# A quantiser without its two small scale operations, and LayerNorm shifts made on another engine

## The chip, the cores and the metric

One Trainium2 chip, one of its cores. The metric is device time in microseconds (us) of one execution of the kernel. The engines are TensorE (PE, its weight loads PEld), VectorE (DVE), ScalarE (ACT), GpSimd (POOL) and SyncE (SP, which issues DMAs).

## What is computed

Eight sequences x of 512 tokens by 128 features go through a block of three residual parts: half a quantised feed-forward, attention, half a quantised feed-forward, each on a LayerNorm of its input.

```python
def ffn(lhs, rhs):                                   # rhs [128, 128]
    lhs_scale = maximum(max(abs(lhs), axis=2), 1e-12) / 127   # one per token
    rhs_scale = maximum(max(abs(rhs), axis=0), 1e-12) / 127   # one per column
    q_lhs, q_rhs = round(lhs / lhs_scale), round(rhs / rhs_scale)   # int8
    return (q_lhs @ q_rhs) * lhs_scale * rhs_scale

x = x + 0.5 * ffn(layernorm(x), rhs)
x = x + attention(layernorm(x), Wq, bq, Wk, bk, Wv, bv, Wo, bo, nrope_freq)
x = x + 0.5 * ffn(layernorm(x), rhs)
```

Attention has 2 heads of 64, half of each rotated by position, and an exact softmax with the row maximum. LayerNorm is (x - mean) / sqrt(var + 1e-5), without weights.

## The kernel before

A sequence is held as a tile of 128 partitions by 4 row groups (NT = 4) of 128 features. The work on one sequence is cut into stages, and a step s runs each stage on another sequence: A, the first feed-forward, on sequence s+3; L, the LayerNorm of attention, on s+2; B, the projections, rotation and operands, on s+1; C, scores, softmax and values, on s; D, the output projection, on s-1; E, the last feed-forward, on s-2. Steps -3 to 0 are written out by hand as a prologue, `step(1)` follows, steps 2 to 4 are a hardware loop, 5 to 8 are written out again, and `last_ffn` ends the kernel. All stages run in steps 2 to 4 only. Each engine has its own order of instructions, written by hand, and the engines wait for one another on semaphores.

LayerNorm goes over three engines. VectorE's `statistics` makes mean and variance of four row groups (`f_mv`, `f_var`, or `a_mv`, `a_var`). GpSimd's `layernorm_rstd` (line 368) raises the variance to the power -0.5 (`f_rstd`, `a_rstd`). VectorE's `shift` (line 696) makes -mean x rstd (`f_shift`, `a_shift`), four elements a partition, and ScalarE's `normal_rows` (line 473) writes the normalised rows with it as the bias (`f_xn`, `a_xn`). `f_` tiles hold slots 0 to 3 for stage A and 4 to 7 for stage E. `shift_a` stands between the row maxima of the second head, `shift_l` and `shift_e` in the tail of VectorE's step, the one before `dequantise_a`, the other between `dequantise_a` and `dequantise_e`.

The quantiser is `row_scales` and `quantise` (lines 752 to 776) on VectorE: the greatest absolute value of each row (`f_amax`), then `f_scale` = max(f_amax, 1e-12) / 127, its reciprocal `f_inv`, its half `f_half`, then the rows times `f_inv` (`f_xs`) and rounded to bf16 (`f_q`). In steps 2 to 4 it takes both stages at once, 8 row groups. TensorE transposes `f_q` (line 1069) and multiplies, and `dequantise` (line 799) makes `f_y` of the product, `f_half` and `rhs_scale`. After `quantise`, VectorE's step goes on with `normalise` of the first head, the addition of the attention output to X (line 848), the statistics of L and E, and the two `dequantise`.

GpSimd's step, in order: the addition of `c_out` to X (line 388), `rstd_a`, the rotation of q and of k (lines 319 to 323), `low_part` of q (writes `q_lo`, line 333) and of k (writes `k_hl`, line 337), `rstd_l`, `rstd_e`, and the additions of `f_y` to X (lines 347 and 342). In the prologue VectorE takes the rotation and the low part of k of sequence 0 itself.

Of the kernel before, what the change touches and what calls it, by code (L numbers as in the profile page):

```python
# [22 lines left out]
def macaron_block(nc, x_d, wq_d, bq_d, wk_d, bk_d, wv_d, bv_d, wo_d, bo_d, freq_d, rhs_d, out_d):  # L23
# [29 lines left out]
    with ctx:  # L53
# [297 lines left out]
        def _(pool):  # L351
# [16 lines left out]
            def layernorm_rstd(rstd, var, n0, n1, var_ok, rstd_ok, xn_ok, count):  # L368
# [76 lines left out]
        def _(act):  # L445
# [27 lines left out]
            def normal_rows(b, xn, sh, rstd, o, shifted, xn_ok, used, tiles=range(NT)):  # L473

                if tiles[0] == 0:
                    act.wait_ge(*shifted)
                    after(act, (True, *used))
                for t in tiles:
                    last = a.activation(xn[:, o + t:o + t + 1, :], tile_of(b, t), ACT.Identity, bias=sh[:, o + t:o + t + 1],  # L479
                                        scale=rstd[:, o + t:o + t + 1])  # L480
                if tiles[-1] == NT - 1:
                    last.then_inc(xn_ok, 1)
# [128 lines left out]
        def _(dve):  # L611
# [28 lines left out]
            def ffn_weight_back():  # L640


                dve.wait_ge(k_act, 1)
                v.tensor_scalar(base[:, 1:2], base[:, 0:1], 1.0, None, ALU.add)
                dve.wait_ge(k_pe, 2)
                const(v.tensor_copy(rhs_q[:, :], M1[:, 0:E // 2].bitcast(BF16)))
                v.reciprocal(base[:, 2:3], base[:, 1:2])
                dve.wait_ge(k_pe, 3)
                const(v.tensor_copy(rhs_scale[:, :], M2[:, 0:E]))
                dve.wait_ge(k_pool, 4)  # L650
                v.tensor_scalar(expo[:, :], expo[:, :], 1.0 / HALF, None, ALU.mult)
                const(v.tensor_scalar(base[:, 3:4], base[:, 2:3], SDT_L, MIN_L * BASE_FREQUENCY, ALU.mult, ALU.add))
# [42 lines left out]

            def shift(sh, mv, rstd, o, rstd_ok, shift_ok, xn_ok, count):

                dve.wait_ge(rstd_ok, count)
                after(dve, (True, xn_ok, count - 1))
                v.scalar_tensor_tensor(sh[:, o:o + NT], mv[:, o:o + NT, 0], -1.0, rstd[:, o:o + NT], ALU.mult, ALU.mult).then_inc(shift_ok, 1)  # L700

            def rows(xn, b, mv, rstd, o, rstd_ok, xn_ok, count):
# [30 lines left out]

            def shift_a(s):
                shift(f_shift, f_mv, f_rstd, 0, fa_rstd_ok, fa_shift_ok, f_xn_a, cnt("A", s))

            def shift_l(s):
                shift(a_shift, a_mv, a_rstd, 0, a_rstd_ok, a_shift_ok, a_xn_ok, cnt("L", s))

            def shift_e(s):  # L740
                shift(f_shift, f_mv, f_rstd, NT, fe_rstd_ok, fe_shift_ok, f_xn_e, cnt("D", s))

            def add_bias(s, i):
# [8 lines left out]
            def row_scales(s):  # L752

                lo, hi = slots(s)
                for stage, ok in (("A", f_xn_a), ("E", f_xn_e)):
                    if runs(stage, s):
                        dve.wait_ge(ok, cnt(stage, s))
                v.tensor_reduce(f_amax[:, lo:hi], f_xn[:, lo:hi, :], AX.X, ALU.max, apply_absolute_value=True).then_inc(f_amax_ok, 1)  # L758
                dve.wait_ge(f_amax_ok, rounds(s))
                v.tensor_scalar(f_scale[:, lo:hi], f_amax[:, lo:hi], 1e-12, 1.0 / INT8_MAX, ALU.max, ALU.mult).then_inc(f_scale_ok, 1)  # L760
                dve.wait_ge(f_scale_ok, rounds(s))
                v.reciprocal(f_inv[:, lo:hi], f_scale[:, lo:hi]).then_inc(f_inv_ok, 1)
                v.tensor_scalar(f_half[:, lo:hi], f_scale[:, lo:hi], 0.5, None, ALU.mult).then_inc(f_half_ok, 1)
# [35 lines left out]
            def dequantise(s, o, mm, bank, ok):  # L799
# [15 lines left out]
            def step(s):  # L815
# [440 lines left out]
```

## Time and profile before

| | |
|---|---|
| median of the runs | 215.09 us (214.84 to 215.4, 3 runs) |
| span of the profiled execution | 213.1 us |
| TensorE busy | 188.3 us, 88% |
| VectorE busy | 175.8 us, 82%, 546 instructions |
| ScalarE busy | 132.8 us, 62% |
| GpSimd busy | 113.6 us, 53%, 145 instructions |
| granted clock of TensorE | 0.996 of full speed |

The times below come from one profiled execution, whose span runs from its first to its last instruction. Busy time does not tell what an engine was doing while it was busy: an instruction that is held by something counts as busy too.

### The profile page before, as it was taken

Reading aid. Unit: us, or ns where it says so; the run is one execution under the profiler, and the core shown is the slowest. Engines: PE = TensorE matmul, PEld = TensorE weight load, DVE = VectorE, ACT = ScalarE, POOL = GpSimd, SP = SyncE. Lnnn points to the kernel's source line nnn. Section 1 sums busy time; section 2 is a strip of 40 time slices with the busy share of each in tenths; the row PEclk is TensorE's granted clock in tenths of the full one; section 3 lists DMA queues with packets and bytes.
Section 4 is the critical chain, followed back from the end, with each engine's and each line's share of the span. In section 5 each row is a group of like instructions: output and inputs, shape, how many; then the busy total and the mean of one; then the engine's idle time right before and its main releaser. Section 6 shows DMA issues by size and latency. Waiting matters only on the chain.

```text
span 213.1 us, 4626 instructions
## 1 busy us (share of the span) xinstructions
PE 188.3 (88%) x1476; PEld 169.1 (79%) x1476; DVE 175.8 (82%) x546; ACT 132.8 (62%) x256; POOL 113.6 (53%) x145
## 2 busy tenths in 40 slices
PE   0285987998999999999999999999999999999751
PEld 0184975988988989897989788979898999898650
DVE  4988889997889898999899989987778866467894
ACT  2034677776577868776978687866777673564301
POOL 5177644691496639338943794386566643001241
PEclk9999999999999999999999999999999999999998
DMA  3523311001100200021002100210021003000111
GB/s 105 88 98 104 96 34 22 0 5 28 25 3 0 49 3 0 0 54 49 0 0 49 49 0 0 48 50 5 0 49 52 0 2 98 3 0 3 49 49 49
DMA packets 5184, 7.02 MB, mean 33 GB/s; under 512 B 944, under 2 KB 2224, under 8 KB 5168
## 3 DMA queue, kind: packets, MB, share of 16 engines
q1 hardware_dynamic: 5168, 6.82, 12.1%
q8 instruction: 9, 0.15, 0.3%
q14 instruction: 7, 0.06, 0.1%
HBM read 2.62 MB, written 2.10 MB: 22 GB/s over the span
## 4 chain that ended last, share of the span: by engine, by line
PE 56%; DVE 25%; issue 8%; ACT 3%; DMA 3%; SPq 2%; POOL 2%; DVEq 1%; ACTq 0%; POOLq 0%
PE ST L985 10%; PE M L992 8%; PE OB L985 7%; PE SM L940 6%; PE ST L972 5%; PE ST L973 5%; DVE f_amax L758 3%; DMA X<-in_L_attn_x 3%; DVE f_xs L771 2%; DVE f_y L805 2%; PE M L1056 2%; DVE f_scale L760 2%; PE SM L1014 2%; DVE f_stats L686 2%; PE M L1110 2%
## 5 line engine op out<-in xcount | busy, mean ns | idle before, releaser
L663 DVE TENSOR_REDUCE q_lo<-SM 128x1 fp32r<-128x512 f32 x64 | 42.7, 686 | 10.0 <-PE SM L940 9.6
L456 ACT ACTIVATE PT<-ST 128x512 f32<-128x512 f32 x64 | 34.7, 594 | 12.7 <-PE ST L973 12.6
L372 POOL TENSOR_TENSOR f_rstd<-f_var,half_pow 128x4 f32<-128x4 f32 x16 | 16.5, 1033 | 38.3 <-DVE f_var L694 38.3
L985 PE MATMUL ST<-V,PT 128*128 128x66 f32 (+1 forms) x256 | 32.2, 275 | 0.5 <-ACT PT L456 0.5
L985 PEld LDWEIGHTS OB<-V,PT 128*128 128x128 f32 x256 | 31.2, 192 | 1.8 <-issue 0.6
L985 PE MATMUL OB<-V,PT 128*128 128x66 f32 (+1 forms) x256 | 32.4, 274 | 0.0
L985 PEld LDWEIGHTS ST<-V,PT 128*128 128x128 f32 x256 | 30.9, 191 | 1.0 <-ACT PT L456 0.6
L940 PE MATMUL SM<-AK,AQ 128*128 128x512 f32 x64 | 28.9, 459 | 1.0 <-DVE q_lo L663 0.9
L992 PE MATMUL M<-w_qkv,xnT 128*128 128x128 f32 x192 | 27.9, 282 | 0.7 <-ACT xnT L497 0.7
L972 PE MATMUL ST<-AQ,AK 128*128 128x512 f32 x64 | 27.6, 432 | 0.0
L992 PEld LDWEIGHTS M<-w_qkv,xnT 128*128 128x128 f32 x192 | 24.4, 191 | 1.5 <-ACT xnT L497 1.1
L973 PE MATMUL ST<-BQ,BK 65*128 65x512 f32 x64 | 25.3, 396 | 0.0
L479 ACT ACTIVATE f_xn<-X,f_shift,f_rstd 128x128 f32<-128x128 f32 (+1 forms) x56 | 23.4, 484 | 2.9 <-DVE f_shift L700 2.9
L372 POOL TENSOR_TENSOR a_rstd<-a_var,half_pow 128x4 f32<-128x4 f32 x8 | 8.1, 1017 | 27.5 <-DVE a_var L694 27.5
L805 DVE SCALAR_TENSOR_TENSOR f_y<-M,f_half,rhs_scale 128x128 f32<-128x128 f32 x60 | 17.0, 344 | 0.0
L466 ACT ACTIVATE AQ<-SM 128x512 fp32r<-128x512 f32 x16 | 9.6, 597 | 9.6 <-PE SM L1004 9.6
L686 DVE BATCH_NORM_STATS2 f_stats<-X 128x6 f32<-128x128 f32 (+1 forms) x64 | 13.9, 280 | 2.0 <-DMA X<-in_L_attn_x 1.4
L940 PEld LDWEIGHTS SM<-AK,AQ 128*128 128x128 f32 x64 | 12.0, 190 | 3.5 <-DVE q_lo L663 2.5
L462 ACT ACTIVATE BQ<-M 65x512 fp32r<-65x512 f32 x16 | 9.5, 592 | 7.5 <-PE M L953 7.1
L972 PEld LDWEIGHTS ST<-AQ,AK 128*128 128x128 f32 x64 | 12.1, 190 | 1.6
L973 PEld LDWEIGHTS ST<-BQ,BK 65*128 65x128 f32 x64 | 12.2, 190 | 1.5
L347 POOL TENSOR_TENSOR X<-f_y,X 128x512 f32<-128x512 f32 (+1 forms) x7 | 8.9, 1274 | 8.3 <-DVE f_y L805 8.3
(134 smaller groups left out, 397.1 us busy)
## 6 DMA issues: line engine op xcount, KB each, us to landing
X<-in_L_attn_x SPq DMA_DIRECT2D x8, 256.0 KB, 2.6
BK<-AK SPq DMA_DIRECT2D x16, 128.0 KB, 2.2
out<-X SPq DMA_DIRECT2D x7, 256.0 KB, 2.0
out<-X SPq DMA_DIRECT2D x2, 128.0 KB, 1.8
rhs_sb<-in_L_ffn_rhs SPq DMA_DIRECT2D x1, 64.0 KB, 2.4
w_qkv<-in_L_attn_Wq SPq DMA_DIRECT2D x1, 64.0 KB, 2.1
w_qkv<-in_L_attn_Wk SPq DMA_DIRECT2D x1, 64.0 KB, 2.1
w_qkv<-in_L_attn_Wv SPq DMA_DIRECT2D x1, 64.0 KB, 1.9
```

What stands on the lines that cost most here:

```text
L372: g.tensor_tensor(rstd[:, n0:n1], var[:, n0:n1], half_pow[:, n0:n1], ALU.pow).then_inc(rstd_ok, 1)
L456: a.activation(PT[h][:, kt, :], ST[kt % 2][:, :], ACT.Exp, scale=SCALE).then_inc(exp_ok[h], 1)
L466: a.activation(AQ[h][:, :], SM[0][:, :], ACT.Copy).then_inc(aq_ok[h], 1)
L479: last = a.activation(xn[:, o + t:o + t + 1, :], tile_of(b, t), ACT.Identity, bias=sh[:, o + t:o + t + 1], scale=rstd[:, o + t:o + t + 1])
L663: v.tensor_reduce(q_lo[:, h, qt, HD:HD + 1], SM[qt % 2][:, :], AX.X, ALU.max, negate=True).then_inc(max_ok[h], 1)
L686: last = v.bn_stats(st[:, o + t, :], tile_of(b, t))
L805: last = v.scalar_tensor_tensor(f_y[:, o + t, :], bank[:, t * E:(t + 1) * E], f_half[:, o + t:o + t + 1], rhs_scale[:, :], ALU.mult, ALU.mult)
L940: t_.matmul(SM[qt % 2][:, :], AQ[h][:, qt * P:(qt + 1) * P], AK[h][:, :], start=True, stop=True).then_inc(sm_ps[h], 1)
L972: t_.matmul(ST[kt % 2][:, :], AK[h][:, kt * P:(kt + 1) * P], AQ[h][:, :], start=True, stop=False)
L973: t_.matmul(ST[kt % 2][:, :], BK[h][:, kt * P:(kt + 1) * P], BQ[h][:, :], start=False, stop=True).then_inc(st_ps[h], 1)
L985: last = t_.matmul(OB[h][:, qt * VW:(qt + 1) * VW], PT[h][:, kt, qt * P:(qt + 1) * P], V[:, bass.ds(b * NT + kt, 1), h, :].rearrange("p t ...
L992: last = t_.matmul(bank[:, t * E:(t + 1) * E], xnT[:, t * P:(t + 1) * P], w_qkv[:, i, :], start=True, stop=True)
```

## The change

It does four things. The quantiser takes `f_amax` itself in place of `f_scale`: `f_inv` is the reciprocal of `f_amax`, the factor 127 goes into the multiplication that makes `f_xs`, which becomes a scalar_tensor_tensor with two SBUF inputs, and `dequantise` uses `f_amax` with a `rhs_scale` that has 0.5 / 127 in it. `f_scale` and `f_half` are gone. The floor of 1e-12 becomes a 129th column of `f_xn`, written once, which the maximum takes in. And `shift` is gone from VectorE: GpSimd makes the negative mean, then the power, then their product, in `rstd_a`, `rstd_l` and `rstd_e`. Where the rows are made on VectorE (the first ones and the last ones), no shift is needed and none is made.

```diff
-        f_xn = sb("f_xn", [P, 2 * NT, E])
+        f_xn = sb("f_xn", [P, 2 * NT, E + 1])
+        f_negm = sb("f_negm", [P, 2 * NT])
...
+            g.memset(f_xn[:, :, E:E + 1], AMAX_FLOOR).then_inc(floor_ok, 1)
+            g.memset(neg_one[:, :], -1.0).then_inc(floor_ok, 1)
...
+            def layernorm_shift(sh, negm, rstd, n0, n1, negm_ok, rstd_ok, shift_ok, count, nth):
+
+                pool.wait_ge(negm_ok, nth)
+                pool.wait_ge(rstd_ok, count)
+                g.tensor_tensor(sh[:, n0:n1], negm[:, n0:n1], rstd[:, n0:n1], ALU.mult).then_inc(shift_ok, 1)
+
+            def negative_mean(negm, mv, n0, n1, var_ok, negm_ok, count):
+                pool.wait_ge(floor_ok, 2)
+                pool.wait_ge(var_ok, count)
+                g.tensor_tensor(negm[:, n0:n1], mv[:, n0:n1, 0], neg_one[:, n0:n1], ALU.mult).then_inc(negm_ok, 1)
+
             def rstd_a(s):
+                first = isinstance(s, int) and s == -3
+                if not first:
+                    negative_mean(f_negm, f_mv, 0, NT, fa_var_ok, fa_negm_ok, cnt("A", s))
                 layernorm_rstd(f_rstd, f_var, 0, NT, fa_var_ok, fa_rstd_ok, f_xn_a, cnt("A", s))
+                if not first:
+                    layernorm_shift(f_shift, f_negm, f_rstd, 0, NT, fa_negm_ok, fa_rstd_ok, fa_shift_ok, cnt("A", s), cnt("A", s) - 1)
...
-                const(v.tensor_copy(rhs_scale[:, :], M2[:, 0:E]))
+                const(v.tensor_scalar(rhs_scale[:, :], M2[:, 0:E], 0.5, 1.0 / INT8_MAX, ALU.mult, ALU.mult))
...
-            def shift(sh, mv, rstd, o, rstd_ok, shift_ok, xn_ok, count):
-
-                dve.wait_ge(rstd_ok, count)
-                after(dve, (True, xn_ok, count - 1))
-                v.scalar_tensor_tensor(sh[:, o:o + NT], mv[:, o:o + NT, 0], -1.0, rstd[:, o:o + NT], ALU.mult, ALU.mult).then_inc(shift_ok, 1)
-
...
+                if isinstance(s, int) and s == FIRST:
+                    dve.wait_ge(floor_ok, 1)
                 v.tensor_reduce(f_amax[:, lo:hi], f_xn[:, lo:hi, :], AX.X, ALU.max, apply_absolute_value=True).then_inc(f_amax_ok, 1)
                 dve.wait_ge(f_amax_ok, rounds(s))
-                v.tensor_scalar(f_scale[:, lo:hi], f_amax[:, lo:hi], 1e-12, 1.0 / INT8_MAX, ALU.max, ALU.mult).then_inc(f_scale_ok, 1)
-                dve.wait_ge(f_scale_ok, rounds(s))
-                v.reciprocal(f_inv[:, lo:hi], f_scale[:, lo:hi]).then_inc(f_inv_ok, 1)
-                v.tensor_scalar(f_half[:, lo:hi], f_scale[:, lo:hi], 0.5, None, ALU.mult).then_inc(f_half_ok, 1)
+                v.reciprocal(f_inv[:, lo:hi], f_amax[:, lo:hi]).then_inc(f_inv_ok, 1)
                 dve.wait_ge(f_inv_ok, rounds(s))
...
-                    last = v.tensor_tensor(f_xs[:, o:o + NT, :], f_xn[:, o:o + NT, :],
-                                           f_inv[:, o:o + NT].unsqueeze(2).broadcast_to([P, NT, E]), ALU.mult)
+                    last = v.scalar_tensor_tensor(f_xs[:, o:o + NT, :], f_xn[:, o:o + NT, 0:E], INT8_MAX,
+                                                  f_inv[:, o:o + NT].unsqueeze(2).broadcast_to([P, NT, E]), ALU.mult, ALU.mult)
...
-                    last = v.scalar_tensor_tensor(f_y[:, o + t, :], bank[:, t * E:(t + 1) * E], f_half[:, o + t:o + t + 1],
+                    last = v.scalar_tensor_tensor(f_y[:, o + t, :], bank[:, t * E:(t + 1) * E], f_amax[:, o + t:o + t + 1],
                                                   rhs_scale[:, :], ALU.mult, ALU.mult)
...
             def step(s):
...
-                if runs("A", s):
-                    shift_a(s)
                 if runs("C", s):
                     row_max(s, 1, (2, 3))
                 quantise(s)
...
-                if runs("L", s):
-                    shift_l(s)
                 if runs("A", s):
                     dequantise_a(s)
-                if runs("D", s) and not (isinstance(s, int) and s == LAST - 1):
-                    shift_e(s)
                 if runs("E", s):
                     dequantise_e(s)
```

`rstd_l` and `rstd_e` are extended as `rstd_a` is; in `rstd_l` the first one and in `rstd_e` the last one make no shift. The calls of `shift_a` and `shift_l` in the prologue are gone too, and `last_ffn` is changed as `quantise` and `dequantise` are.

## Rows read from the trace of the kernel before

**Rows 1.** The page's chain that ended last, share of the span by engine.

```profile
PE 56%; DVE 25%; issue 8%; ACT 3%; DMA 3%; SPq 2%; POOL 2%; DVEq 1%; ACTq 0%; POOLq 0%
```

**Rows 2.** Busy time by stretch: its length, then each engine's; steps 1 and 3.

```profile
54.93:74.99 20.06, 20.06 (x163) 18.41 (x161) 17.72 (x55) 14.31 (x28) 13.11 (x16) 1.00 0.06 14
...
96.50:118.10 21.60, 21.13 (x170) 18.85 (x169) 19.94 (x61) 16.53 (x32) 13.84 (x17) 1.00 0.09 24
```

**Rows 3.** Timeline of VectorE, quantiser of step 3: start, duration (us), line, operation.

```profile
105.44 1.22 DVE L758 TENSOR_REDUCE f_amax<-f_xn 128x8 f32<-128x1024 f32 x1 [0.57 <-ACT f_xn L479]
106.69 1.04 DVE L760 TENSOR_SCALAR f_scale<-f_amax 128x8 f32<-128x8 f32 x1
107.77 0.20 DVE L762 RECIPROCAL f_inv<-f_scale 128x8 f32<-128x8 f32 x1
107.89 1.08 DVE L763 TENSOR_SCALAR f_half<-f_scale 128x8 f32<-128x8 f32 x1
108.89 1.28 DVE L771 TENSOR_TENSOR f_xs<-f_xn,f_inv 128x512 f32<-128x512 f32 x2
110.20 0.69 DVE L776 TENSOR_SCALAR f_q<-f_xs 128x1024 bf16<-128x1024 f32 x1
```

**Rows 4.** Timeline of GpSimd, the same stretch.

```profile
106.43 1.27 POOL L333 TENSOR_TENSOR q_lo<-qk,q_hi 128x512 fp32r<-128x512 f32 x1 [0.17 <-ACT q_hi L503]
107.67 1.27 POOL L337 TENSOR_TENSOR k_hl<-qk,k_hl 128x512 fp32r<-128x512 f32 x1
```

**Rows 5.** Timeline of VectorE and GpSimd, quantiser of step 1 (4 row groups).

```profile
64.66 1.31 POOL L333 TENSOR_TENSOR q_lo<-qk,q_hi 128x512 fp32r<-128x512 f32 x1 [0.22 <-ACT q_hi L503]
64.80 1.71 DVE L771 TENSOR_TENSOR f_xs<-f_xn,f_inv 128x512 f32<-128x512 f32 x1
65.92 1.72 POOL L337 TENSOR_TENSOR k_hl<-qk,k_hl 128x512 fp32r<-128x512 f32 x1
66.55 1.39 DVE L776 TENSOR_SCALAR f_q<-f_xs 128x512 bf16<-128x512 f32 x1
```

**Rows 6.** Timeline of VectorE and TensorE, tail of step 3 and start of step 4.

```profile
114.91 0.16 DVE L700 SCALAR_TENSOR_TENSOR a_shift<-a_mv,a_rstd 128x4 f32<-128x4 f32 x1
115.03 1.12 DVE L805 SCALAR_TENSOR_TENSOR f_y<-M,f_half,rhs_scale 128x128 f32<-128x128 f32 x4
...
116.21 0.16 DVE L700 SCALAR_TENSOR_TENSOR f_shift<-f_mv,f_rstd 128x4 f32<-128x4 f32 x1
116.29 1.13 DVE L805 SCALAR_TENSOR_TENSOR f_y<-M,f_half,rhs_scale 128x128 f32<-128x128 f32 x4
...
118.89 0.65 PE L1110 MATMUL M<-ident,o_tok 128*128 128x128 f32 x4 [0.33 <-DVE o_tok L672]
```

**Rows 7.** Timeline of all engines, places in the prologue.

```profile
26.44 1.29 POOL L333 TENSOR_TENSOR q_lo<-qk,q_hi 128x512 fp32r<-128x512 f32 x1
27.37 0.91 DVE L337 TENSOR_TENSOR k_hl<-qk,k_hl 128x512 fp32r<-128x512 f32 x1
...
32.05 0.86 DVE L700 SCALAR_TENSOR_TENSOR a_shift<-a_mv,a_rstd 128x4 f32<-128x4 f32 x1
...
45.13 1.23 DVE L760 TENSOR_SCALAR f_scale<-f_amax 128x4 f32<-128x4 f32 x1
...
48.71 0.40 PE L1069 MATMUL M<-ident_b,f_q 128*128 128x128 bf16 x4 [0.97 <-DVE f_q L776]
```

**Rows 8.** Timeline of VectorE, the quantiser of `last_ffn`.

```profile
206.66 0.17 DVE L760 TENSOR_SCALAR f_scale<-f_amax 128x4 f32<-128x4 f32 x1
```

**Rows 9.** Groups by line and shape, GpSimd then VectorE: busy us, mean ns, idle before.

```profile
L424 POOL TENSOR_TENSOR trig<-sines 128x64 f32<-128x64 f32 x1 | 0.3, 293 | 0.0
L319 POOL TENSOR_TENSOR rope_c<-qk,cos 128x256 f32<-128x256 f32 x15 | 11.0, 732 | 4.0 <-DVE qk L749 4.0
...
L805 DVE SCALAR_TENSOR_TENSOR f_y<-M,f_half,rhs_scale 128x128 f32<-128x128 f32 x60 | 17.0, 344 | 0.0
L657 DVE TENSOR_TENSOR c_out<-M,bo_row 128x128 f32<-128x128 f32 x1 | 0.3, 292 | 0.0
```

More of the change, by code:

```diff
@@ L17 @@
 INT8_MAX = 127.0
+AMAX_FLOOR = 1e-12
 LN_EPS = 1e-5
@@ L372, in layernorm_rstd @@
                 g.tensor_tensor(rstd[:, n0:n1], var[:, n0:n1], half_pow[:, n0:n1], ALU.pow).then_inc(rstd_ok, 1)
+            def layernorm_shift(sh, negm, rstd, n0, n1, negm_ok, rstd_ok, shift_ok, count, nth):
[6 more added lines that the diff above has]
+                g.tensor_tensor(negm[:, n0:n1], mv[:, n0:n1, 0], neg_one[:, n0:n1], ALU.mult).then_inc(negm_ok, 1)
             def rstd_a(s):
+                first = isinstance(s, int) and s == -3
+                if not first:
+                    negative_mean(f_negm, f_mv, 0, NT, fa_var_ok, fa_negm_ok, cnt("A", s))
                 layernorm_rstd(f_rstd, f_var, 0, NT, fa_var_ok, fa_rstd_ok, f_xn_a, cnt("A", s))
+                if not first:
+                    layernorm_shift(f_shift, f_negm, f_rstd, 0, NT, fa_negm_ok, fa_rstd_ok, fa_shift_ok, cnt("A", s), cnt("A", s) - 1)
             def rstd_l(s):
+                first = isinstance(s, int) and s == -2
+                if not first:
+                    negative_mean(a_negm, a_mv, 0, NT, a_var_ok, a_negm_ok, cnt("L", s))
                 layernorm_rstd(a_rstd, a_var, 0, NT, a_var_ok, a_rstd_ok, a_xn_ok, cnt("L", s))
+                if not first:
+                    layernorm_shift(a_shift, a_negm, a_rstd, 0, NT, a_negm_ok, a_rstd_ok, a_shift_ok, cnt("L", s), cnt("L", s) - 1)
             def rstd_e(s):
+                last = isinstance(s, int) and s == LAST - 1
+                if not last:
+                    negative_mean(f_negm, f_mv, NT, 2 * NT, fe_var_ok, fe_negm_ok, cnt("D", s))
                 layernorm_rstd(f_rstd, f_var, NT, 2 * NT, fe_var_ok, fe_rstd_ok, f_xn_e, cnt("D", s))
+                if not last:
+                    layernorm_shift(f_shift, f_negm, f_rstd, NT, 2 * NT, fe_negm_ok, fe_rstd_ok, fe_shift_ok, cnt("D", s), cnt("D", s))
             def add_c_out(s):
@@ L478, in normal_rows @@
                 for t in tiles:
-                    last = a.activation(xn[:, o + t:o + t + 1, :], tile_of(b, t), ACT.Identity, bias=sh[:, o + t:o + t + 1],
+                    last = a.activation(xn[:, o + t:o + t + 1, 0:E], tile_of(b, t), ACT.Identity, bias=sh[:, o + t:o + t + 1],
                                         scale=rstd[:, o + t:o + t + 1])
@@ L706, in rows @@
                 for t in range(NT):
-                    last = v.tensor_scalar(xn[:, o + t:o + t + 1, :], tile_of(b, t), mv[:, o + t, 0:1], rstd[:, o + t:o + t + 1],
+                    last = v.tensor_scalar(xn[:, o + t:o + t + 1, 0:E], tile_of(b, t), mv[:, o + t, 0:1], rstd[:, o + t:o + t + 1],
                                            ALU.subtract, ALU.mult)
@@ L732, in stats_e @@
                 statistics(s - 1, f_stats, f_mv, f_var, NT, E_STATS, cnt("D", s), half_x2 if at_end else None)
[L734 to L741, printed above, removed]
             def add_bias(s, i):
@@ L778, in last_ffn @@
             def last_ffn(s):
-                xn, xs, q, y = (buf[:, NT:2 * NT, :] for buf in (f_xn, f_xs, f_q, f_y))
+                xn, xs, q, y = (buf[:, NT:2 * NT, 0:E] for buf in (f_xn, f_xs, f_q, f_y))
                 rows(f_xn, s - 2, f_mv, f_rstd, NT, fe_rstd_ok, f_xn_e, cnt("E", s))
@@ L783, in last_ffn @@
                 for j in range(2):
-                    v.tensor_tensor(half(xs, j), half(xn, j), half(f_inv[:, NT:2 * NT], j).unsqueeze(2).broadcast_to([P, NT // 2, E]),
-                                    ALU.mult).then_inc(half_xs[j], 1)
+                    v.scalar_tensor_tensor(half(xs, j), half(xn, j), INT8_MAX, half(f_inv[:, NT:2 * NT], j).unsqueeze(2).broadcast_to([P, NT // 2, E]),
+                                           ALU.mult, ALU.mult).then_inc(half_xs[j], 1)
                     dve.wait_ge(half_xs[j], 1)
@@ L792, in last_ffn @@
                         i = NT + j * NT // 2 + t
-                        last = v.scalar_tensor_tensor(f_y[:, i, :], HALF_Y[j][:, t * E:(t + 1) * E], f_half[:, i:i + 1],
+                        last = v.scalar_tensor_tensor(f_y[:, i, :], HALF_Y[j][:, t * E:(t + 1) * E], f_amax[:, i:i + 1],
                                                       rhs_scale[:, :], ALU.mult, ALU.mult)
@@ L905, in _ @@
             stats_l(0)
-            shift_l(0)
             dequantise_a(0)
```

14 lines of the change are left out of this document (6 added, 8 removed).

## The prediction, made before the changed kernel was run

> **What bounds the kernel now.** I first read the chain that ended last: TensorE 56% of the span, VectorE 25% [rows 1]. Then the stretches of one step each [rows 2]. A step without both feed-forward ends lasts 20.06 us with TensorE busy for all of it. The loop steps s=2 and s=3, where one quantiser serves both feed-forward blocks (8 row groups), last 21.6 us with TensorE partly idle. In order of time, the chain there runs ScalarE rows, `f_amax`, the quantiser, the VectorE tail, `o_tok`, the transposes on TensorE and back through the exponentials. So what VectorE saves there counts, up to 21.6 - 20.06 = 1.5 us a step; elsewhere TensorE covers it. s=4 leaves VectorE at `f_q` for TensorE.
>
> **What the two scale operations really cost.** In a loop step they take 1.04 and 1.08 us on eight elements [rows 3]; with nothing beside it `f_scale` takes 0.17 [rows 8]. The timeline of GpSimd says why: `f_scale` starts at 106.69 and ends at 107.73, when GpSimd's `q_lo` ends (106.43 + 1.27 = 107.70); `f_half` ends at 108.97, when `k_hl` ends (107.67 + 1.27 = 108.94) [rows 3, 4]. They are waits for GpSimd, not work. The question is whether their successors wait instead. Step 1 answers [rows 5]: there the multiplication `f_xs`, normally 0.69, starts at 64.80 behind a `q_lo` begun at 64.66 and takes 1.71, ending 0.6 after `q_lo`. `k_hl` then takes 1.72 instead of 1.27, because `f_xs` holds it up, and `f_q` takes 1.39 and ends 0.3 after `k_hl`. So `q_lo`, `k_hl`, `f_xs` and `f_q` run one after another, whichever engine they are on. `f_shift` in the form that now carries `f_xs`, scalar_tensor_tensor with two SBUF inputs, is held too: 0.86 for `a_shift` in the prologue against 0.16 [rows 6, 7].
> The Trainium skill, "SBUF — State Buffer", section "Who interferes with whom", states this: VectorE with two SBUF inputs, or a two-port mode, excludes a GpSimd instruction that reads SBUF, for the whole instruction. By that rule, the trace agrees (1.71 against 0.69), and it speaks against this change. Without it the sum would be that of rival A.
>
> **The loop step, worked out.** Before: five pieces in a row from `q_lo`'s start, 106.43 + 2.51 (`q_lo`, `k_hl`) + 1.28 + 0.69 = 110.91, measured end of `f_q` 110.89, 4.46 after `q_lo`'s start [rows 3, 4]. After:
> - GpSimd's `rstd_a` comes before both rotations and the low parts, and gains two operations. The nearest row is a 128x64 product, 0.29, and one of 256 elements takes 0.73 [rows 9]: 2.3 ns an element, so I estimate 0.16 for 4 elements. Bounds: 0.1 and 0.35. The shift waits for the power just before it; I take 0.1 for that, of the size of the 0.17 that `q_lo` stood before ScalarE released it [rows 4]. Sum: 0.16 for the negative mean, 0.1 + 0.16 for the shift, 0.4 in all (bounds 0.25 and 0.8). Queued behind are `rotate` (q and k), `low_part` and through them ScalarE's `q_high` and TensorE's `k_operand`.
> - `q_lo` waited 0.17 for ScalarE's `q_hi` after the rotation of k was through [rows 4]. So 0.17 of the 0.4 is covered and `q_lo` starts about 106.65.
> - VectorE: `f_amax` ends at 106.67 (8 more elements of 1024: nothing). The reciprocal starts at once, 0.20, and `f_xs` asks at 106.93, behind `q_lo`. From `q_lo`'s start step 1 needed 3.28 to the end of `f_q` (64.66 to 67.94); with twice the data in `f_xs` and `f_q`, 0.59 and 0.27 more: 4.14. End 110.8 against 110.89. Gain 0.1 (bounds: gain 0.25, loss 0.5 with `q_lo` at 107.0 or an order that puts `f_xs` in between).
> - Scalar_tensor_tensor in place of tensor_tensor for `f_xs`: the four-element one takes 0.16, no more than its neighbours [rows 6]; at 128 elements from PSUM the two kinds take 344 and 292 ns [rows 9]. So 0 to 0.05 each; I take 0.1 for all that lie on the path.
> - The tail. `a_shift` goes (114.91 to 115.03: 0.12) and `f_shift` between the two groups of `f_y` goes (1.26 from one group's start to the next, for 1.12 of work, less the usual overlap: about 0.2): 0.32 on VectorE. TensorE follows where it stood idle before the transposes of `o_tok`, 0.33 [rows 6]. I take 0.25 (bounds 0.15 and 0.33).
> - The `f_shift` between the row maxima goes too, but the row maxima behind it wait for TensorE anyway: nothing. ScalarE's `rows_a` stands behind the exponentials in its order, long after the power: nothing. For `rows_l` the shift of `rstd_l` is ready about when VectorE's was: nothing. They delay `add_e` and `add_a` by nothing, as those wait for `f_y`.
> Sum for s=2, 3, 4: 3 x 0.1 + 2 x 0.25 = 0.8.
>
> **Prologue.** `rstd_a(-1)` stands before GpSimd's `q_lo`, which VectorE's `k_hl` (27.37, 0.91) already waited for, to 26.44 + 1.29 = 27.73 [rows 7]. 0.4 later `q_lo` makes `k_hl` 0.4 later, on the chain; 0.75 if VectorE's rotation holds the new operations as well. `shift_l(-1)`, 0.86 beside GpSimd's addition, goes from between the row maxima: gain 0.8. Net gain about 0.4. At `quantise(0)` TensorE stood 0.97 waiting for `f_q` [rows 7]; `f_scale` there took 1.23, held as above. `q_lo` comes 0.4 earlier with the rest (VectorE's addition of `X`, which holds the rotation back, is that much earlier), and as `f_xs` now runs between `q_lo` and `k_hl`, not behind both, the order of step 1 saves 0.3 more, as the 4.46 against 4.14 above. Gain at that point 0.7 in all, and it is carried through the steps that TensorE bounds. The first quantiser waits for the load of x, the new memsets run while GpSimd waits for the first statistics: nothing.
>
> **End.** In `last_ffn` nothing is beside: `f_scale` and its step to the next, 0.20 [rows 8]. `f_half` overlapped. `quantise(8)` gains 0.2 as well, but the `X` addition behind it waits for TensorE's second half of the output product: 0.05. The last power has no added operation. Gain 0.25.
>
> **Total.** 0.8 + 0.7 + 0.25 = 1.75, less 0.1 for the new form, 1.65. Span 213.1 goes to 211.45. The median of the runs, 215.09, lies 2.0 above the span, and I keep that: 213.4.
>
> **Rival A, the scale work counts in full.** VectorE's own path without waits: `f_xs` from 106.93, 1.28, `f_q` 0.69, end 108.9 instead of 110.9; TensorE caps it at 1.5, 1.5 and about 1.0 in the three steps. With 1.0 at `quantise(0)` and 0.25 at the end: 5.2, so 209.9. For it: if the new form were not held. Against: [rows 5] and `a_shift`'s 0.86. The Trainium skill, "VectorE: DVE Perf Modes", section "Rules for kernel authors", says to minimise the count of VectorE operations; taken alone it gives this rival. 0.1.
> **Rival B, VectorE wins the order.** If both `f_xs` and `f_q` run before `k_hl`, `f_q` ends about 109.8 (107.9 + 1.28 + 0.69, less overlap), 1.1 early, so 0.9 to 1.0 more than forecast in each of three steps: 213.4 - 2.8 = 210.6, and 212 if it happens in some of them only. Against: in step 1 `k_hl` slipped in before `f_q`. 0.14.
> **Rival C, slower: the longer `rstd_a` on GpSimd.** It decides from about 0.7 us of added time: then `q_lo` starts at 107.0 or comes behind the first `f_xs`, and the row of five begins 0.3 to 0.5 later, `f_q` at 111.3; less the tail's 0.25 that is 0.2 lost a step, 0.6 for three, and the prologue, with `k_hl` 0.75 late and the low parts later too, loses 0.4 instead of gaining 0.7; less the 0.25 of the end that is 0.75 lost, 215.8. For: each added operation waits for the one ahead. Against: small products at 0.29 for 64 elements. 0.12.
> **Rival D, no change.** The delay on GpSimd and the tail cancel (added time about 0.6): 214.5 to 215.6. 0.2.
> **The forecast**, 212.4 to 214.4: 0.44.
>
> **Chances.** 0.3% (0.65 us) is about what a measurement of this kernel can tell from no change. Faster 0.67 (forecast, A, B), same 0.21, slower 0.12. The range 211.0 to 215.5 leaves out A, most of C and a part of B.
>
> **What would show it.** Right: in the loop steps `f_xs` takes about 1.6 or more where it took 0.64, `f_q` ends within 0.3 of where it did after `f_amax`, `q_lo` starts some 0.2 later, the two `f_y` groups stand back to back, the step lasts 21.2 to 21.4. `k_hl` in the prologue is 0.4 late. Wrong: `f_xs` at 0.64 beside `q_lo` (A); `k_hl` behind `f_q` (B); added operations of over 0.3 each (C).

## The result and the profile after

The changed kernel takes 214.78 us (median of 20 runs, 214.16 to 215.72). The kernel before took 215.93 us beside it (20 runs, 214.84 to 217.38; the three runs that gave the 215.09 of the forecast are the first three of them). The ratio is 0.9942, with a 95% interval of 0.992 to 0.9964: faster by 0.6%. The forecast was 213.4. It had the direction, and the range of 211.0 to 215.5 holds the time, but 213.4 is 1.4 us too low.

The head of the page of the changed kernel: span, then busy time, share of the span and instructions of each engine, then the granted clock in 40 slices, and the chain that ended last by engine.

```profile
span 213.2 us, 4643 instructions
PE 189.6 (89%) x1476; PEld 171.2 (80%) x1476; DVE 169.9 (80%) x499; ACT 132.7 (62%) x256; POOL 122.6 (58%) x189
PEclk9998599999999999999999999999999999999997
PE 59%; DVE 20%; issue 8%; ACT 3%; DMA 3%; POOL 3%; SPq 2%; DVEq 1%; ACTq 0%; POOLq 0%
```

VectorE lost 47 instructions and 5.9 us of busy time; GpSimd gained 44 and 9.0 us. In the chain VectorE went from 25% to 20% and TensorE from 56% to 59% [rows 1]. The profiled span is as long as before (213.1), because this execution ran the fourth and fifth slice, from 16 to 27 us, at a lower TensorE clock. So two things have to be told apart: what the edits did, and what the clock did.

**The loop step.** Timeline of VectorE and GpSimd, quantiser of step 3, in the changed kernel (start, duration in us, line, operation).

```profile
106.55 1.23 DVE L777 TENSOR_REDUCE f_amax<-f_xn 128x8 f32<-128x1032 f32 x1 [0.57 <-ACT f_xn L511]
107.81 0.20 DVE L779 RECIPROCAL f_inv<-f_amax 128x8 f32<-128x8 f32 x1
108.05 3.19 DVE L787 SCALAR_TENSOR_TENSOR f_xs<-f_xn,f_inv 128x512 f32<-128x512 f32 x2
111.27 0.69 DVE L792 TENSOR_SCALAR f_q<-f_xs 128x1024 bf16<-128x1024 f32 x1
...
107.72 1.28 POOL L337 TENSOR_TENSOR q_lo<-qk,q_hi 128x512 fp32r<-128x512 f32 x1
108.96 1.72 POOL L341 TENSOR_TENSOR k_hl<-qk,k_hl 128x512 fp32r<-128x512 f32 x1
```

Compare [rows 3, 4]. The two scale operations are gone, and the two `f_xs`, 1.28 us before, take 3.19: the same wait under another name. From the start of `f_amax` to the end of `f_q` it is 5.41 us; it was 5.45. `f_q` ends 4.24 after `q_lo`'s start (forecast 4.14, before 4.46), and `q_lo` starts 1.17 after the start of `f_amax` (before 0.99).

**The tail and GpSimd.** Timeline of the same step's tail, VectorE and then GpSimd.

```profile
116.00 2.16 DVE L821 SCALAR_TENSOR_TENSOR f_y<-M,f_amax,rhs_scale 128x128 f32<-128x128 f32 x8
...
114.73 0.20 POOL L389 TENSOR_TENSOR a_negm<-a_mv,neg_one 128x4 f32<-128x4 f32 x1 [4.04 <-DVE a_var L726]
114.88 1.02 POOL L378 TENSOR_TENSOR a_rstd<-a_var,half_pow 128x4 f32<-128x4 f32 x1
116.04 0.20 POOL L384 TENSOR_TENSOR a_shift<-a_negm,a_rstd 128x4 f32<-128x4 f32 x1
```

The eight `f_y` stand back to back where [rows 6] had a shift in front and one between. Each operation added on GpSimd takes 0.20, and the shift comes 0.14 after the power. The steps, from one `f_amax` to the next, last 21.39, 21.19 and 20.46 us where they lasted 21.60, 21.56 and 20.81: 0.93 us gained in three steps. In a stretch of 21.40 us TensorE is now busy for 20.96, where it was 21.13 of 21.60 [rows 2]:

```profile
97.50:118.90 21.40, 20.96 (x172) 18.87 (x169) 19.41 (x57) 16.52 (x32) 15.42 (x23) 1.00 0.09 25
```

**The clock.** Windows of the changed kernel (length, busy time of PE, PEld, DVE, ACT and POOL, granted clock, DMA), and TensorE's timeline there.

```profile
18.00:20.00 2.00, 0.00 (x0) 0.00 (x0) 1.56 (x6) 1.79 (x5) 1.91 (x7) 0.88 0.42 124
20.00:22.00 2.00, 1.22 (x5) 0.82 (x5) 1.90 (x5) 0.60 (x1) 1.79 (x5) 0.50 0.47 131
22.00:24.00 2.00, 2.00 (x11) 1.94 (x12) 0.07 (x1) 0.00 (x0) 0.00 (x0) 0.50 0.36 75
24.00:26.00 2.00, 2.00 (x12) 1.94 (x11) 1.86 (x10) 1.55 (x2) 1.22 (x3) 0.50 0.17 64
```
```profile
20.09 1.12 PE L1035 MATMUL M<-ident,a_xn 128*128 128x128 f32 x4 [2.55 <-DVE a_xn L733]
21.89 2.08 PE L997 MATMUL M<-w_qkv,xnT 128*128 128x128 f32 x8 [0.69 <-ACT xnT L529]
```

TensorE stands idle for 2.55 us and goes on at 0.50 of full clock, the 1.2 GHz level of its two (the other is 2.4), until about 26 us. The eight products of line 997 take 2.08 us. In the profiled execution of the kernel before, TensorE stood idle for 1.78 us, all slices are at full clock and the same eight take 1.16. Six microseconds at half clock cost it some 1.4 us (VectorE's addition of `b_qk` comes 1.86 later, of which 0.49 was there at 12 us already, where the load of the second sequence landed that much later).

### The profile page after: what moved, and what is told of

Same layout as the page of the kernel before. It is cut to its first block, busy times and chain, and to the rows that moved or that the text cites. A ratio compares the mean times of both kernels' runs of the same rounds, so it can differ in the third digit from the quotient of the medians.

```text
span 213.2 us, 4643 instructions
## 1 busy us (share of the span) xinstructions
PE 189.6 (89%) x1476; PEld 171.2 (80%) x1476; DVE 169.9 (80%) x499; ACT 132.7 (62%) x256; POOL 122.6 (58%) x189
## 4 chain that ended last, share of the span: by engine, by line
PE 59%; DVE 20%; issue 8%; ACT 3%; DMA 3%; POOL 3%; SPq 2%; DVEq 1%; ACTq 0%; POOLq 0%
PE ST L990 10%; PE M L997 10%; PE OB L990 7%; PE SM L945 6%; PE ST L977 5%; PE ST L978 5%; DVE f_xs L787 3%; DMA X<-in_L_attn_x 3%; PE M L1061 3%; DVE f_amax L777 2%; DVE f_y L821 2%; PE M L1115 2%; PE SM L1019 2%; DVE f_stats L718 2%; DVE q_lo L695 2%
## 5 line engine op out<-in xcount | busy, mean ns | idle before, releaser
L997 PE MATMUL M<-w_qkv,xnT 128*128 128x128 f32 x192 | 29.7, 295 | 0.7 <-ACT xnT L529 0.7
L997 PEld LDWEIGHTS M<-w_qkv,xnT 128*128 128x128 f32 x192 | 26.1, 203 | 1.6 <-ACT xnT L529 1.2
L389 POOL TENSOR_TENSOR f_negm<-f_mv,neg_one 128x4 f32<-128x4 f32 x14 | 3.0, 212 | 30.5 <-DVE f_var L726 30.5
L821 DVE SCALAR_TENSOR_TENSOR f_y<-M,f_amax,rhs_scale 128x128 f32<-128x128 f32 x60 | 16.7, 343 | 2.1 <-PE M L1089 1.1
L787 DVE SCALAR_TENSOR_TENSOR f_xs<-f_xn,f_inv 128x512 f32<-128x512 f32 x15 | 17.2, 1162 | 0.4
L323 POOL TENSOR_TENSOR rope_c<-qk,cos 128x256 f32<-128x256 f32 x15 | 10.9, 728 | 5.8 <-DVE qk L766 5.7
```

The lines of the kernel that those rows point to most:

```text
L787: last = v.scalar_tensor_tensor(f_xs[:, o:o + NT, :], f_xn[:, o:o + NT, 0:E], INT8_MAX, f_inv[:, o:o + NT].unsqueeze(2).broadcast_to([P, N ...
L997: last = t_.matmul(bank[:, t * E:(t + 1) * E], xnT[:, t * P:(t + 1) * P], w_qkv[:, i, :], start=True, stop=True)
```

## The experiments

Times are medians, the ratio is to the kernel before run together with it, and "span at full clock" is the mean span of those executions whose mean granted clock is 0.99 or more, with their number. It is a rough sieve: it takes the mean over a whole execution. "Fill" stands for products on TensorE whose result nobody reads (`keep_clock`); they keep it busy where it would stand idle.

| kernel | time, us | ratio, 95% interval | span at full clock |
|---|---|---|---|
| before, in all comparisons | 215.26 to 215.93 | 1 | 213.0 (22 of 59) |
| changed | 214.78 | 0.9942, 0.992 to 0.9964 | none of 20 |
| e1, quantiser part alone | 213.92 | 0.9922, 0.9887 to 0.9957 | 211.2 (2 of 12) |
| e2, shift part alone | 215.54 | 1.0015, 0.9977 to 1.0052 | 213.6 (5 of 12) |
| e3, changed, more fill | 213.62 | 0.9893, 0.9843 to 0.9942 | 211.5 (3 of 6) |
| e4, before, more fill | 215.07 | 0.9977, 0.9945 to 1.0009 | 213.1 (4 of 12) |
| e10, changed, still more fill | 213.38 | 0.9909, 0.9878 to 0.9941 | 211.6 (6 of 6) |
| e11, before, still more fill | 215.06 | 0.9996, 0.9968 to 1.0025 | 213.3 (7 of 12) |
| e6, `rstd_a` behind the low part | 213.79 | 0.9915, 0.9876 to 0.9953 | 210.9 (1 of 8) |
| e7, changed, `q_lo` late | 212.73 | 0.986, 0.9817 to 0.9904 | 209.3 (1 of 6) |
| e9, before, `q_lo` late | 213.47 | 0.9891, 0.9849 to 0.9933 | 210.3 (1 of 6) |
| e8, e7 with e6 and e3 | 211.21 | 0.9798, 0.9763 to 0.9834 | 209.3 (4 of 6) |
| e13, e8 with e10's fill | 211.07 | 0.9813, 0.9776 to 0.985 | 209.1 (4 of 6) |
| e12, e1 with `q_lo` late, more fill | 211.02 | 0.9805, 0.9769 to 0.984 | 209.1 (2 of 5) |

### The two parts alone

e1 is the kernel before with the changed `quantise`, `dequantise` and 129th column only; `shift` stays on VectorE. e2 keeps `f_scale` and `f_half` and moves the shifts only.

> The kernel before with the quantiser part of the change alone; the shifts stay on VectorE. If VectorE's multiplication is held by GpSimd's low parts (the forecast's theory): in the loop steps the two halves of f_xs take about 3.1 us together instead of 1.3, f_q ends about 0.3 us earlier after q_lo's start than before (4.46 to 4.15), the step lasts 21.3 instead of 21.6, and the whole gains 1.0 to 1.6 us less whatever the granted clock costs in the prologue. If the scale work counts in full: f_xs stays at 1.3, the step at 20.1, the whole gains 4 to 5 us.

> The kernel before with the shift part of the change alone; f_scale and f_half stay. Theory: GpSimd's rotations and low parts come 0.45 us later in a step, of which 0.17 was idle before, so f_scale and f_half are held 0.3 longer and f_q ends 0.3 later; the tail after f_q is 0.32 to 0.36 shorter. The step stays within 0.1 of 21.6 us, the whole within 0.7 us of the kernel before. Rival (the shifts are what brought the gain): the step at 21.3, the whole 1 us or more faster.

e1 gains 0.8% (1.4 us), with steps of 21.3 to 21.4 us and the pair of `f_xs` at 3.01, all as the theory had it; e2 gains nothing that can be told from zero by its median. At full clock e2 loses: its five spans are 213.5 and 213.6, and of the kernel before, run together with it, none at full clock is over 213.3. Steps 2 to 4 sum to 63.97 us before, 63.32 in e1, 63.77 in e2 and 63.04 in the changed kernel, so in the loop the parts nearly add up: 0.65 and 0.20 against 0.93. From the start of `f_amax` to the end of `f_q` e1 is 0.22 shorter in each of the three steps and e2 0.18 to 0.20 longer; behind `f_q` e1 changes nothing and e2 gains 0.11, 0.31 and 0.35. So the 0.04 that the changed kernel gains up to `f_q` in step 3 is a gain of the quantiser, nearly used up by the longer `rstd_a`. VectorE in step 3, in e1 and then in e2:

```profile
105.87 3.01 DVE L771 SCALAR_TENSOR_TENSOR f_xs<-f_xn,f_inv 128x512 f32<-128x512 f32 x2
```
```profile
108.14 1.24 DVE L777 TENSOR_SCALAR f_scale<-f_amax 128x8 f32<-128x8 f32 x1
109.41 0.20 DVE L779 RECIPROCAL f_inv<-f_scale 128x8 f32<-128x8 f32 x1
109.53 1.08 DVE L780 TENSOR_SCALAR f_half<-f_scale 128x8 f32<-128x8 f32 x1
```

With the longer `rstd_a` alone, `f_scale` grows from 1.04 [rows 3] to 1.24: it ends with `q_lo`, which starts that much later. That is the 0.2 of the forecast, seen by itself; for e2 I had expected 0.3.

### Is the rest of the wait GpSimd's low part of q?

e7 takes `q_lo` from beside `f_xs` and puts it behind `f_q`; TensorE waits for it ahead of its first use. e9 does the same to the kernel before.

```diff
                     rotate(pool, g, s, 1)
-                    low_part(pool, g, s, 0)
                     low_part(pool, g, s, 1)
+                    pool.wait_ge(f_q_ok, rounds(s))
+                    low_part(pool, g, s, 0)
...
-                if isinstance(s, int) and s == 0:
-                    pe.wait_ge(qlo_ok, cnt("C", s))
                 if h == 0:
+                    pe.wait_ge(qlo_ok, cnt("C", s))
```

> The changed kernel with GpSimd's low part of q in every step made after VectorE's quantiser is through (GpSimd waits for f_q; the low part of k comes first, and TensorE waits for the low part of q where it reads it). It takes nothing away; it takes one of GpSimd's two 1.27 us pieces out of the row that the quantiser stands in. If the five pieces share one door, as forecast: f_xs in the loop steps takes about 2.0 instead of 3.2 us, f_q ends about 4.4 us after f_amax's start instead of 5.4, the loop step lasts 20.3 to 20.6 instead of 21.3, and the whole gains 2 to 3 us on the changed kernel. If f_xs is slow for another reason (its new form, the 129-element rows): f_xs stays near 3.2 and the step near 21.3.

> The kernel before, its two scale operations in place, with the low part of q after the quantiser. Theory: f_scale and f_half in the loop steps fall from 1.05 to about 0.2 us each without being removed, at least one of them; k_hl holds what then stands beside it; f_q ends 0.5 to 0.9 us earlier, the loop step lasts 20.8 to 21.1 instead of 21.6, the whole gains 1.5 to 2.5 us. If the 1.05 us are the operations' own cost on eight elements: they stay and the step stays at 21.6.

Timeline of VectorE and GpSimd in step 3 of e9, then of e7.

```profile
106.90 0.17 DVE L761 TENSOR_SCALAR f_scale<-f_amax 128x8 f32<-128x8 f32 x1
107.11 0.20 DVE L763 RECIPROCAL f_inv<-f_scale 128x8 f32<-128x8 f32 x1
107.22 0.12 DVE L764 TENSOR_SCALAR f_half<-f_scale 128x8 f32<-128x8 f32 x1
107.34 2.38 DVE L772 TENSOR_TENSOR f_xs<-f_xn,f_inv 128x512 f32<-128x512 f32 x2
...
107.71 1.47 POOL L337 TENSOR_TENSOR k_hl<-qk,k_hl 128x512 fp32r<-128x512 f32 x1 [1.20 <-ACT k_hl L511]
```
```profile
106.53 2.38 DVE L788 SCALAR_TENSOR_TENSOR f_xs<-f_xn,f_inv 128x512 f32<-128x512 f32 x2
108.94 0.69 DVE L793 TENSOR_SCALAR f_q<-f_xs 128x1024 bf16<-128x1024 f32 x1
...
107.08 1.28 POOL L341 TENSOR_TENSOR k_hl<-qk,k_hl 128x512 fp32r<-128x512 f32 x1 [0.81 <-ACT k_hl L543]
109.71 1.29 POOL L337 TENSOR_TENSOR q_lo<-qk,q_hi 128x512 fp32r<-128x512 f32 x1 [1.36 <-DVE f_q L793]
```

This settles what the scale operations were: waits for GpSimd. With no GpSimd instruction beside them they take 0.17 and 0.12 instead of 1.04 and 1.08 [rows 3]. Both kernels gain about 2 us from the move, and the loop steps fall by 0.5 to 0.7 each (e7: 20.69, 20.67, 19.88; e9: 20.90, 20.90, 20.14). Of the 2.38 us of the two `f_xs`, 1.1 are still a wait, beside `k_hl`. In e7 that is more than I had expected (2.0), `f_q` ends 4.60 after the start of `f_amax` for 4.4, and the steps miss 20.3 to 20.6 by 0.1; e9 is within all its ranges. The pair takes 2.38 as tensor_tensor in e9 and as scalar_tensor_tensor in e7, so neither the new form nor the rows of 129 make it slow. Taking the second SBUF input of `f_xs` away altogether wasn't tried.

### Where the prologue's gain went

e6 moves GpSimd's `rstd_a(-1)` behind the low part; e3 and e4 add four fill products (`keep_clock(18)` for `keep_clock(14)`) ahead of the first transposes of `a_xn`; e10 and e11 add six there and two behind those transposes.

```diff
             rotate(pool, g, -1, 0)
-            rstd_a(-1)
             low_part(pool, g, -1, 0)
+            rstd_a(-1)
...
-            keep_clock(14)
+            keep_clock(20)
             transpose_xn(-1)
+            keep_clock(2)
```

> The changed kernel with GpSimd's rstd_a(-1) behind its low part of q in the prologue, instead of ahead of it. Theory (the two added operations of rstd_a(-1) push q_lo, which holds VectorE's k_hl, which TensorE waits for): k_hl takes 0.9 instead of 1.4 us and ends 0.5 earlier against f_y before it; the whole 0.4 to 0.5 us faster than the changed kernel at equal granted clock. Rival (the prologue is set by something else): no difference beyond 0.2.

> The changed kernel with four more idle products on TensorE in the prologue (18 instead of 14) between its first feed-forward and the transposes of a_xn. In the profile of the changed kernel TensorE stood idle for 2.5 us there and the granted clock then showed 0.50 from 20 to 26 us, which by the rows made the projections end 1.4 us later. If that clock is what kept the gain small: mean granted clock 0.99 or more, the whole 0.8 to 1.5 us faster than the changed kernel, so 1.6 to 2.5 under the kernel before. If the clock is not the reason: within 0.3 us of the changed kernel (ratio 0.993 to 0.996 to the kernel before).

> The kernel before with the same four idle products. Its profile shows a full clock and 1.8 us of idle time there. If its executions differ in the same way as those of the changed kernel (some at full clock near 215.0, some with the clock down near 216 to 217.3), the filling takes the upper group away: median 0.5 to 1 us lower, near 215. If the clock is down only in the changed kernel: no difference within 0.3 us, or 0.3 slower since the filling is in the way of a_xn's transposes.

> The changed kernel with six more fill products of TensorE ahead of the first a_xn transposes and two more behind them, so that fewer executions show a lower granted clock between 20 and 26 us. Clock theory (the 0.7 us that the forecast lacked against its own base is the clock in the prologue): most executions show a granted clock of 0.985 or more, the span at that clock is 211.1 to 212.0 (as the three of the first fill experiment), the median about 213.2 to 213.7, and against the kernel before with the same fill, in this call, a difference of 1.5 to 1.8 us. Rival (the change itself gains only about 1.2 us whatever the clock): spans at 0.99 and over of 212.0 or more, and a difference of 1.0 to 1.3 to its partner.

> The kernel before with the same fill products as its partner of the changed kernel in this call. Clock theory: its executions at 0.99 and over keep spans of 212.8 to 213.4, fewer of them fall below 0.98, so the median comes to about 214.9 to 215.1, a ratio of 0.996 to 0.998 to the kernel before; its distance to the partner is 1.5 to 1.8 us. Rival: distance 1.0 to 1.3.

Windows and TensorE's timeline of e10, at the place of those above.

```profile
20.00:22.00 2.00, 1.76 (x16) 1.56 (x15) 1.52 (x4) 0.60 (x1) 1.35 (x4) 1.00 0.43 131
22.00:24.00 2.00, 2.00 (x24) 2.00 (x22) 1.71 (x9) 1.57 (x2) 1.03 (x2) 1.00 0.51 127
```
```profile
19.64 0.66 PE L1035 MATMUL M<-ident,a_xn 128*128 128x128 f32 x4 [0.40 <-DVE a_xn L733]
20.99 1.16 PE L997 MATMUL M<-w_qkv,xnT 128*128 128x128 f32 x8 [0.24 <-ACT xnT L529]
```

With TensorE idle for 0.40 and 0.24 us instead of 2.55 and 0.69, all six executions of e10 are at 0.99 or more, and its time is 213.38. Its partner e11 takes 215.06, a difference of 1.68 us, inside the expected 1.5 to 1.8 and outside the rival's 1.0 to 1.3. The same products bring the kernel before nothing measurable (0.9996). The partner isn't all at full clock, though: 5 of its 12 are below 0.99. I had expected a ratio of 0.996 to 0.998 for it. With the smaller fill, e3 is 1.7 us faster than the kernel before, as expected, but has 3 of 6 executions at 0.99 or more where I had expected all, and e4 loses its slowest ones (none of 12 above 216 us, where 12 of 29 of the kernel before are), but its median is only 0.25 lower, not 0.5 to 1. So the larger fill brings all six executions of the changed kernel to full clock and only a part of the other's; e13, with the same fill, has 4 of 6. Why some executions drop and others not isn't settled: in the profiled ones, e1 stayed at full clock with an idle time of 2.50 us there, the kernel before with 1.78 and e8 with 1.51, while e7 dropped with 1.60 and e4 with 1.53.

e6 shows what the forecast had as 0.4 us on `k_hl`: VectorE's `k_hl` takes 0.90 in e6 as it did in [rows 7], 1.40 in the changed kernel. Its time against the changed kernel's can't be told from the clock's scatter; only one of its 8 executions is at full clock.

A second loss shows in every profile that has the shift part, and in none that hasn't: TensorE's scores of sequence 0 wait for ScalarE's `BQ`. Timeline of GpSimd, ScalarE and TensorE in the kernel before, then in e10.

```profile
39.91 0.73 POOL L319 TENSOR_TENSOR rope_c<-qk,cos 128x256 f32<-128x256 f32 x1
42.32 1.06 ACT L503 ACTIVATE q_hi<-qk 128x1024 fp32r<-128x1024 f32 x1
43.28 0.59 ACT L462 ACTIVATE BQ<-M 65x512 fp32r<-65x512 f32 x1
43.95 0.49 PE L972 MATMUL ST<-AQ,AK 128*128 128x512 f32 x1
```
```profile
40.63 0.73 POOL L323 TENSOR_TENSOR rope_c<-qk,cos 128x256 f32<-128x256 f32 x1
43.03 1.06 ACT L535 ACTIVATE q_hi<-qk 128x1024 fp32r<-128x1024 f32 x1 [0.66 <-POOL qk L327]
43.99 0.57 ACT L494 ACTIVATE BQ<-M 65x512 fp32r<-65x512 f32 x1
44.62 0.50 PE L977 MATMUL ST<-AQ,AK 128*128 128x512 f32 x1 [0.59 <-ACT BQ L494]
...
48.28 0.40 PE L1074 MATMUL M<-ident_b,f_q 128*128 128x128 bf16 x4
```

`BQ` stands behind `q_hi` in ScalarE's order, and `q_hi` waits for GpSimd's rotation of q, which starts 0.72 later behind the longer `rstd_a`: from the start of `rstd_a(0)` to the rotation it is 1.76 us, where it was 0.99. So `BQ` and the scores are 0.7 later. Against the kernel before, both at full clock, e10 is 0.23 earlier at `f_amax` of step -1, 0.15 later at that of step 0, 0.91 earlier at the end of `f_q` of step 0, but only 0.44 earlier at `f_amax` of step 1. TensorE no longer waits for that `f_q`: it comes to its transposes at 48.28, 0.43 earlier than before [rows 7], and `f_q` ended at 47.75. e1, which has no longer `rstd_a`, keeps what it gains: 0.84 earlier at that `f_q` and 0.85 at `f_amax` of step 1, at full clock as well.

The 0.91 came another way than forecast. VectorE, then GpSimd, quantiser of step 0 in e10:

```profile
45.49 0.83 DVE L787 SCALAR_TENSOR_TENSOR f_xs<-f_xn,f_inv 128x512 f32<-128x512 f32 x1
46.36 1.39 DVE L792 TENSOR_SCALAR f_q<-f_xs 128x512 bf16<-128x512 f32 x1
...
45.73 1.73 POOL L337 TENSOR_TENSOR q_lo<-qk,q_hi 128x512 fp32r<-128x512 f32 x1
47.42 1.47 POOL L341 TENSOR_TENSOR k_hl<-qk,k_hl 128x512 fp32r<-128x512 f32 x1
```

`q_lo` doesn't start 0.4 earlier than before but 0.68 later (45.05 before), so `f_xs` gets ahead of it, and only `q_lo` stands between `f_xs` and `f_q`.

### With `q_lo` late, is the shift part worth anything?

e8 joins e7, e6 and e3's fill; e13 has e10's fill; e12 is e1 with `q_lo` late and e3's fill, its shifts on VectorE.

> The late low part of q, the swap in the prologue and the four more idle products together, on the changed kernel. If the three causes add: 209.3 to 210.8 us, against 213 to 213.5 of the changed kernel with the idle products alone.

> The quantiser part alone (VectorE still makes the shifts, GpSimd gets no added operation), with the late low part of q, the late low part that gained 2 us on both kernels, and 18 fill products. It differs from the version with all three (211.21 us) by the shift part and the order in the prologue alone. Theory (each shift on VectorE costs 0.1 to 0.2 in the tail of a loop step, and 0.4 in the prologue, where it is held beside GpSimd, for 0.2 a step on GpSimd): 0.7 to 1.0 us above it, 211.9 to 212.2, loop steps of 20.7 to 20.9 (20.69 and 20.67 with the shifts on GpSimd). Rival (GpSimd's longer rstd_a delays q_hi and the first row group as much as the tail gains): 211.0 to 211.4, loop steps of 20.5 to 20.7.

> The best version so far (the change, low part of q behind the quantiser, rstd_a behind the low part in the prologue: 211.21 us) with 20 and 2 fill products instead of 18. Clock theory: its executions are at 0.99 and over with spans of 209.2 to 209.6, the median 211.0 to 211.3. If two products behind the transposes get in the way of the projections instead, the span at 0.99 is 209.7 or more and the median 211.4 or more.

e8's 211.21 misses the expected 209.3 to 210.8; it is what e3's 213.62 comes to less the 2.05 us of e7 and some 0.4 for the swap, so the causes add, but I had put them too high. e13 is in its range of 211.0 to 211.3, with 4 of 6 executions at 0.99 or more. The rival's time holds for e12: 211.02 against 211.21 and 211.07. Yet not in the way it said, as its steps last 20.79 and 20.70 us, inside my theory's 20.7 to 20.9. I had taken the tail as worth 0.1 to 0.2 a step: it is 0.1 in one of the two and nothing in the other, for TensorE waits for `o_tok` only once in these two steps in e12, 0.19 us, and never in e13 (the kernel before waits 0.3 in each): TensorE has become the bound there. In the prologue, e12 is 0.72 us behind e13 at `f_amax` of step -1, and 0.40 ahead at that of step 1; 0.60 of this turn is the wait of e13's scores for `BQ`, which e12 hasn't. What the shift part gains in step -1, it more than gives back in step 0.

e8, e12 and e13 take 2% less than the kernel before, some 4.2 us; the three can't be told apart by their times. e12 is the one I would keep: it has the fewest instructions.

## Why the prediction was right or wrong

- **The scale operations are waits: right.** [rows 3, 4] told it, and e9 shows it: 0.17 and 0.12 us with GpSimd out of the way.
- **The row of five: right.** 4.24 us forecast as 4.14; `q_lo` 0.2 later, as e2 shows alone; `f_amax` to `f_q` gains 0.01 to 0.04 a step, forecast 0.1. The order of step 1 held: `k_hl` ran before `f_q`, so rival B didn't happen. Rival A's 0.64 for each `f_xs` is 1.6. By the Trainium skill ("SBUF — State Buffer", section "Who interferes with whom"), a VectorE instruction with two SBUF inputs and a GpSimd instruction that reads SBUF keep each other out. The traces agree: 3.19 us for the two `f_xs` beside two GpSimd instructions, 2.38 beside one (e7), and 1.28 for the two of the kernel before with none. The new form by itself costs nothing that shows: 0.69 for 512 elements before (tensor_tensor) and in e1 and the changed kernel (scalar_tensor_tensor) where nothing is beside, so the 0.1 that the total took off for it was nothing.
- **The longer `rstd_a`: right in the loop, short in the prologue.** In step 3 it is 0.20 for each operation and 0.14 of waiting, the next rotation 0.46 later; forecast 0.4. In step 0 the rotation is 0.77 later counted from the start of `rstd_a`. Rival C decides from 0.7 in the loop, where it didn't come to that.
- **The tail: right where it was counted.** Behind `f_q`, steps 2 and 3 gained 0.18 and 0.33 us for 0.25 each, and step 4 gained 0.34 where I had counted none. The loop in all: 0.93 for 0.8.
- **The prologue: wrong, and too large.** The "net gain about 0.4" is 0.23 at `f_amax` of step -1 in e10 and gone at that of step 0. At `f_q` of step 0 e10 gained 0.91 for 0.7, which is luck: `q_lo` came 0.68 later, not 0.4 earlier, and with it another order. And "carried through the steps that TensorE bounds" was wrong for the whole change: 0.44 arrived. I had costed what the longer `rstd_a` did to `k_hl` in step -1 and not what it did to the rotation of step 0, which feeds TensorE's scores.
- **The end: right.** About 0.2 for 0.25.
- **The base: the step that failed.** "The median of the runs, 215.09, lies 2.0 above the span, and I keep that." That span was of an execution at full clock, 0.996, and the sum has no term for TensorE's clock: I let the changed kernel run as those three had. What the runs showed in its place: none of the changed kernel's 20 executions is at 0.99 or more, and only 22 of the 59 of the kernel before whose clock is on record are. With fill (e10) all six are, and the time is 213.38, 1.4 us under the 214.78 without; that 1.4 is what the forecast missed. Counted from the base it is two shares: the kernel before has a median of 215.93 beside the changed one, 0.84 above the median of three I started from, and the gain is 1.15 where I had 1.65.
- **The gain at full clock: nearly right, by terms that cancel.** Against its partner e11, e10 gains 1.68 by the medians and 1.7 by the spans at full clock (two of e11's seven lie high, at 213.6 and 214.0); against the 213.0 of the kernel before at full clock it is 1.4. In the profiled spans it is 1.6, 213.1 to 211.5: 0.44 at step 1, 0.86 in the loop, 0.3 in the rest, for 0.7, 0.8 and 0.25 less 0.1. That 213.38 meets the forecast's 213.4 to the decimal is luck: the executions of the kernel before at full clock take 214.8 on average, 0.3 under my base. The 214.78 lies in rival D's range, but its mechanism, no gain, isn't what happened: at equal clock the change gains 1.4 to 1.7 us. It is nearer to what the shift part does alone (e2).
- **What isn't shown.** That the gain without fill, 1.15, is smaller than 1.68 isn't clear of noise: the interval of the ratio, 0.992 to 0.9964, is 0.8 to 1.7 us. Nor is it shown why the changed kernel's executions drop more often.

## What to carry to other kernels

When an instruction of eight elements takes 1 us, look for what ends at the same moment on the neighbouring engine before counting its removal as a gain; moving that neighbour was worth 2 us here, removing the small operations by themselves (e1) 1.4. When small work moves to another engine, follow it through each place where another engine waits for that engine, the prologue's steps one by one: here that part gained 0.2 us in the loop and lost more in the prologue. And before forecasting from one profile, see whether its clock is that of a typical run: here TensorE's lower level behind one idle stretch cost as much as the change gains.

## What the hardware showed that I had not expected

- The held pair of `f_xs` in the changed kernel lets one GpSimd instruction in between: `q_lo`, `f_xs`, `k_hl`, `f_xs`, so that the pair takes 3.19 us and `k_hl` 1.72 for 1.27. In this row, and in that of [rows 5], the two engines take turns.
- Executions of one kernel differ by up to 2.6 us in span (212.8 to 215.4 for the kernel before), with a mean granted clock of 0.995 down to 0.975, though not strictly in step: at 0.987 there are spans from 213.2 to 214.7. In the profiles the low stretch ahead of the loop lies between 18 and 28 us, and from 28 to 200 us every one is at full clock. Some fall again at the end: e12's profile, at full clock up to 203 us, shows 0.78 to 206 and 0.50 to 209, and a mean of 0.989.
- A power of 128x4 elements on GpSimd takes 1.02 us, and a product of 128x4 elements 0.20.
